# Fused tokenizer, attention and routed experts: where the softmax reciprocals and the first norm's statistics stand in VectorE's order

## The diff under test

VectorE's order of a turn is changed, nothing else. The reciprocals of head s are taken in step s, behind `probs_t_l(s - 2)` and in front of `o_low`, where before they stood in step s + 1, behind `maxes(s + 1)`; those of heads 0 and 1 stay where they were. `ln1_stat` goes from the end of step 4 to the end of step 8.

```diff
                 for s in STEPS:
                     if s < HEADS:
                         maxes(i, s)
-                    if s <= HEADS:
-                        invs(i, s - 1)
+                    if s == 2:
+                        invs(i, 1)
                     if s == 2 and leads:
                         xt_low(i, part)
                     if s < HEADS + 2:
                         probs_t_l(i, s - 2)
+                    if s < HEADS:
+                        invs(i, s)
                     if s == 4 and follows:
                         ln2_apply(i - 1, isinstance(i, int) and i == 1)
...
                     if s >= 4 and leads:
                         v_low(i, part, s - 4)
-                    if s == 4 and two_follow:
+                    if s == 8 and two_follow:
                         ln1_stat(i + 2)
```

## What the kernel has to compute

```python
h = concat(tokens(x), txt)                              # 32 x 165 x 192
q, k, v = split(layernorm(h) @ W_qkv + b_qkv)           # 8 heads of 192
attn = softmax(einsum('bhqd,bhkd->bhqk', q, k)) / sqrt(192)
h = h + einsum('bhal,bhlv->bhav', attn, v) @ W_proj + b_proj
h = h + experts_top2_of_8(layernorm(h))
```

## Where the time went without the edit

| | before |
|---|---|
| time, median of 3 | 2283.24 us |
| profiled execution: time, span | 2287.52 us, 2285.7 us |
| TensorE busy (matmul) | 2046.9 us, 90% |
| VectorE, GpSimd, ScalarE busy | 1579.5, 1209.4, 1193.0 us |
| mean granted TensorE clock | 0.949 |
| stretch 300 to 960 us (stage 2): TensorE busy | 623.30 us of 660 |

### Profiler output for the unedited kernel

The page is one execution under the profiler, slowest core; times in us unless marked ns, Lnnn a source line. Parts: engine busy times, 40 slices in busy tenths (PEclk is TensorE's granted clock), DMA queues, the critical chain, the costliest instruction groups (busy, mean ns, idle before and its releaser), DMA issues.

```text
span 2285.7 us, 59387 instructions
## 1 busy us (share of the span) xinstructions
PE 2046.9 (90%) x17550; PEld 1925.1 (84%) x17550; DVE 1579.5 (69%) x5773; ACT 1193.0 (52%) x3994; POOL 1209.4 (53%) x2823
## 2 busy tenths in 40 slices
PE   3478999999999999999999999999999399999997
PEld 3368888898888889988888888898888399999997
DVE  3444777777777777777777777777777366766774
ACT  2343555555555555555555555555555145555553
POOL 0122556565665566565656565565665325555554
PEclk9687999999999999999999999999999699999999
DMA  9476444434444444444444444344444224444432
GB/s 197 84 211 183 114 114 118 127 103 110 112 129 110 113 114 129 110 109 110 116 124 108 109 121 129 104 110 111 118 119 124 45 50 74 73 78 80 79 57 26
DMA packets 306911, 248.89 MB, mean 109 GB/s; under 512 B 87010, under 2 KB 299585, under 8 KB 306801
## 3 DMA queue, kind: packets, MB, share of 16 engines
q1 hardware_dynamic: 249788, 217.03, 36.4%
q0 software_dynamic: 41984, 19.26, 6.3%
q10 hardware_dynamic: 15093, 12.03, 1.9%
HBM read 121.13 MB, written 108.18 MB: 100 GB/s over the span
## 4 chain that ended last, share of the span: by engine, by line
POOL 37%; issue 30%; PE 21%; DVE 5%; DMA 3%; POOLq 2%; ACT 2%; SPq 0%; DVEq 0%; ACTq 0%
PE bank L1607 19%; POOL slot_rows L783 8%; POOL probs_n L807 8%; POOL probs_n L806 5%; POOL tick L685 2%; POOL rs L727 2%; DMA bias_raw<-in_L_attn_b_qkv 1%; POOL x_norm L745 1%; POOL h_res L789 1%; POOL out_rows L888 1%; PE bank L1905 1%; POOL x_norm L746 1%; POOL rms L753 1%; POOLq L479 1%; DMA img<-in_x 1%
## 5 line engine op out<-in xcount | busy, mean ns | idle before, releaser
L806 POOL TENSOR_TENSOR probs_n<-probs,row_inv 83x128 f32<-83x128 f32 x512 | 203.4, 397 | 409.8 <-DVE row_inv L1336 408.6
L994 ACT ACTIVATE probs<-bank,neg_max 83x165 f32<-83x165 f32 x512 | 197.5, 390 | 209.1 <-DVE neg_max L1331 206.3
L1772 PE MATMUL bank<-ident,probs_n 83*128 83x83 f32 x1024 | 165.8, 261 | 104.5 <-POOL probs_n L807 65.5
L888 POOL DMA_INDIRECT out_rows<-y_out,token_i x128 | 206.3, 1612 | 87.0 <-issue 75.0
L1772 PEld LDWEIGHTS bank<-ident,probs_n 83*128 83x128 f32 x1024 | 105.3, 147 | 162.8 <-POOL probs_n L807 137.0
L783 POOL DMA_INDIRECT slot_rows<-z_row,slot_i x128 | 220.4, 1722 | 40.3 <-issue 37.3
L1607 PE MATMUL bank<-xt_h,wq_h 128*128 128x166 f32 x768 | 213.6, 278 | 1.9 <-DVE o_l L1352 1.9
L1607 PE MATMUL bank<-xt_l,wq_hb 128*128 128x166 f32 x768 | 213.6, 278 | 0.0
L1607 PE MATMUL bank<-xt_h,wq_l 128*128 128x166 f32 x768 | 213.5, 278 | 0.0
L1607 PE MATMUL bank<-xt_h,wq_hl 128*128 128x166 f32 x768 | 213.3, 278 | 0.0
L1607 PE MATMUL bank<-xt_l,wq_h 128*128 128x166 f32 x768 | 212.1, 276 | 0.0
(11 more groups left out here) (257 smaller groups left out, 8204.5 us busy)
## 6 DMA issues: line engine op xcount, KB each, us to landing
v_rows<-v_out SPq DMA_DIRECT2D x128, 288.0 KB, 2.6
v_rows<-v_out SPq DMA_DIRECT2D x128, 240.0 KB, 2.8
v_h<-v_rows SPq DMA_DIRECT2D x64, 384.0 KB
v_l<-v_rows SPq DMA_DIRECT2D x64, 384.0 KB
v_rest<-v_rows SPq DMA_DIRECT2D x192, 126.0 KB
q_h<-q_h SPq DMA_DIRECT2D x32, 330.0 KB, 3.5
slot_rows<-empty_row ACTq DMA_DIRECT2D x8, 1313.0 KB
zs_in<-slot_rows SPq DMA_DIRECT2D x32, 328.2 KB
```

The lines of the kernel that those rows point to most:

```text
L806: nc.gpsimd.tensor_tensor(probs_n[:, g % 2, t, 0:KEYS], main, inv.to_broadcast([T0, KEYS]), ALU.mult)
L888: pool.indirect_dma_start(out=out, out_offset=bass.IndirectOffsetOnAxis(ap=token_i[:, c, t:t + 1], axis=0), in_=y_out[:, c % 2, t, :], in_ ...
L994: nc.scalar.activation(probs[:, g % 3, t, 0:S], src[:, t, 0:S], ACT.Exp, bias=neg_max[:, g, t:t + 1], accum_out=row_sum[:, g, t:t + 1]).th ...
L1772: last = nc.tensor.transpose(probs_t_bank[:, part * SP + t * T0:part * SP + (t + 1) * T0], probs_n[:, g % 2, t, part * KEYS:(part + 1) * K ...
```

## Forecast, written ahead of the run

TensorE was taken to bound stage 2, idle mostly behind GpSimd's scaling. Of 2.13 us a turn 0.66 stays, leaving 1.47, over 32 turns 47 us: 2238 us, range 2218 to 2266.

## Timing with the edit

New time over old: 0.9593, so faster.

The change took the time from 2282.76 us (median of 4 runs) to 2190.72 us (median of 4, 2185.53 to 2194.62): a ratio of 0.9593, 95% interval 0.9571 to 0.9615. The span of the profiled execution fell from 2285.7 to 2187.7 us, its mean granted TensorE clock rose from 0.949 to 0.968.

What follows compares the result with a forecast made beforehand.

Steps and rivals of the forecast that it cites:

- the wait for GpSimd would fall by 1.47 us a turn: Stage 2, before the transposes of the probabilities: TensorE's 2.13 us a turn behind GpSimd's scaling, less 0.66 that stays.
- What was said to stay, at heads 0 and 3: TensorE's waits for GpSimd: 0.30 us at head 0 stays, 0.36 us at head 3 mostly stays.
- 1.47 us of idle time are worth 1.47 us of time: Stage 2: the 1.47 us a turn of TensorE idle time removed counted fully as time, 47 us over 32 turns.
- TensorE's clock does not enter: Stage 2: the forecast gain came from TensorE's waits alone, 47 us; no term was given for its clock.
- the price: VectorE waits for the same step's exponentials; costs little, as it waits 62.6 us before the outputs' low parts anyway.
- the wait for its low part: TensorE's wait before the transposes of the probabilities, behind VectorE's low part: 12.7 us, said to stay.
- both causes at head 4: Reciprocals behind low parts and next head's maxima, and statistics with a 0.78 us DMA wait; TensorE loses 0.89 us there.

## Looking back

### Why the prediction was right in direction and half the size

**The main cause.** TensorE stood still at head 4 of every turn, because VectorE came late to what TensorE needed next, and the change ended that: on the mean of 28 turns, from the last product ahead of head 4's transposes to the first one behind them it took 1.80 us before and 0.33 after, where the mean turn fell from 51.18 to 47.94 us. VectorE was late because a later sequence's statistics, which wait for a DMA, and then the next head's row maxima stood in front of head 4's reciprocals. Both halves of the change are needed: with the statistics' move alone the kernel took 2227.93 us, with the reciprocals' move alone 2250.36 us, with both 2190.72, against 2282.76 to 2285.72 before.

**That the wait for GpSimd would fall by 1.47 us a turn: right.** Its idle time in the trace fell from 2.13 to 0.65 us a turn, 1.48. What was said to stay, at heads 0 and 3, stayed in the idle column (0.37 us at head 3 in a turn after, 0.36 in one before), though from start to start head 3 gained 0.21 us.

**That 1.47 us of idle time are worth 1.47 us of time: the step that failed.** Counted from start to start of TensorE's products, the waits that went were worth some 2.4 us a turn, 68 us over the 28 turns compared, where the idle column fell by 0.87 in all. At head 4 of one turn the profile shows 0.89 + 0.35 = 1.24 us idle, but from the last product ahead of the wait to the first product behind the transposes 2.18 us passed, and 0.33 in the kernel after: 1.85 us. The difference is what the profile books as busy: products that start every 0.08 us are drawn 0.25 us long, so the last one covers 0.17 us of the wait; the first pair of transposes is drawn 0.36 us long, where four of them take 0.24 us in the kernel after; and behind the second pair the next product starts only after 0.33 us. What is left beside TensorE's busy share is therefore less than the time in which it waits. The Trainium skill says it in Perfetto Trace Analysis, Tensor Engine Instruction (MATMUL, LD_WEIGHTS): the end of a TensorE instruction is an estimate, not something observed. This trace agrees, with 1.85 us lost for 1.24 us shown.

**That TensorE's clock does not enter: the term left out.** Behind head 4 the granted clock before was 0.57 from 1050 to 1054 us, mostly 1.2 GHz, where a product of 384 columns took 0.52 us for 0.34. Turns alike at head 4 took 49.9 us without such a stretch and 50.9 with one; on the mean it is some 0.81 us a turn, an estimate of 25 us over 31 turns. With twelve extra products put in front of head 4's transposes in the kernel before, and nothing else changed, the stretches went and the time fell by 18 us (13 to 24). So the clock's share of the 92 us lies between 13 and 25. No single standstill before the fall was long: the longest wait of the stage for GpSimd was 1.5 us. The Trainium skill, TensorE: Matmul & The Clock Gate, A second HAM failure mode: psum-queue depth-cycling, tells of a kernel whose clock swings between its two levels because TensorE is briefly idle often; this trace agrees, with 0.89 and 0.35 us ahead of the fall in one turn.

**That the price, VectorE waiting for the same step's exponentials, costs little: right for VectorE, but the wait for its low part did not stay as it was.** VectorE waited 24.5 us for them in 28 turns, 0.9 us a turn, and its wait in front of the outputs' low parts fell from 62.6 us in 26 turns to 34.6 in 28. But TensorE's wait for VectorE's low part, which was to stay, rose from 0.49 to 1.10 us a turn, nearly all at head 7 (0.54 us from start to start). There it took the place of the waits for GpSimd, so head 7 gained 0.14 us in all.

**Which half does what.** The prediction named both causes at head 4, the reciprocals' place and the statistics with their DMA wait, and priced them as one. With only the reciprocals moved, GpSimd was in time, but the statistics still stood in front of the next head's maxima and the low part of head 3, and TensorE's waits for VectorE were 67.2 us in the stretch from 300 to 1640 us, against 12.7 before. Part of that delay is not the statistics' own: the second norm's squares, which stand right behind them, took 0.66 us on the mean for 0.33 before, 0.65 us more over the two of a turn; with both halves moved they took 0.38. With only the statistics moved, most of head 4's wait and all falls of the clock were gone, and 1.14 us a turn were left at heads 3, 4, 6 and 7, which the reciprocals' place then gives.

### What to carry to other kernels

Price a wait of TensorE from the start of the last product in front of it to the start of the first behind it, and take off what the same products take where nothing waits; the idle column alone gave 1.24 us for 1.85. Where TensorE stands still in every turn, read the granted clock in the microseconds behind it, and compare turns with and without a fall that are alike in their waits: here it added some 0.8 us a turn to waits worth some 2.4. An operation whose result is needed late, and which waits for a DMA, should not stand, in an engine's fixed order, ahead of work that the bottleneck needs next; moved alone, these statistics brought 56 to 58 of the 92 us.

### What the runs showed of the hardware

The second norm's squares on VectorE took 0.33 us on the mean before, but 0.66 us with the reciprocals alone moved, where most of them fall together with GpSimd's addition to the residual: the 44 that met it took 0.74 us on the mean, the 10 that did not 0.32. In one turn of that kernel a square took 1.05 us beside a GpSimd addition that took 1.13 us, where 1.00 is its usual length:

```profile
1078.95 1.13 POOL L789 TENSOR_TENSOR h_res<-h_res,proj_bias 83x384 f32<-83x384 f32 x1
1079.25 1.05 DVE L1383 CUSTOM_DVE_ANT_0 square<-z_row 83x192 f32<-83x192 f32 x1
```

The Trainium skill, SBUF — State Buffer, SBUF: two separate sides, describes a port pair that VectorE's operations with two operands in SBUF and GpSimd's share, and that one of the two holds for a whole instruction; the rows agree in that both engines' operations were longer where they met, though no run here was made to separate it.
